# Second attention of a two-layer block: latent query rows projected while the 64 best keys are picked, and the two heads of a pair taken apart

### What is the reference?

```python
# The second block, shortened. b = 4 batches, s = 256 tokens, H = 16 heads
qr = _rmsnorm(hidden_states @ q_a_w.T, q_a_ln_w)                 # rank 192
q_nope, q_pe = (qr @ q_b_w.T).reshape(b, s, H, 128 + 64) split   # q_pe gets _rope
c_kv, k_pe = hidden_states @ kv_a_w.T split at 64                # k_pe gets _rope, one for all heads
k_nope, v = (_rmsnorm(c_kv, kv_a_ln_w) @ kv_b_w.T) split         # per head
iq = (qr @ idx_wq_b_w.T).reshape(b, s, 16, 128)                  # first 64 get _rope
ik = _layernorm(hidden_states @ idx_wk_w.T, ...)                 # first 64 get _rope
iw = hidden_states @ idx_wproj_w.T * 16 ** -0.5
idx_scores = einsum('bqh,bhqk->bqk', iw, relu(einsum('bqhd,bkd->bhqk', iq, ik)))
idx_scores = where(causal, idx_scores, -inf)
_, top_idx = top_k(idx_scores, 64)                               # the 64 best keys of each query
allowed = keep(top_idx) & causal
scores = einsum('bqhd,bkhd->bhqk', [q_nope, q_pe], [k_nope, k_pe]) * 192 ** -0.5
attn = softmax(where(allowed, scores, -1e9))
out = einsum('bhqk,bkhd->bqhd', attn, v) @ o_w.T
# ahead of it: a gated recurrence, a first attention (16 heads), an FFN with rounded weights
# behind it: a gate, and a gated FFN whose three weights are made ternary by their mean |w|
```

### What does the change do?

- The rows of a pair are projected in two ways. Its 128 latent rows (64 of each head) are one projection for each half of the tokens, with the absorbed weights read in place; its 128 rotary rows are another. Each pair so takes four groups of five matmuls, as before, and the latent ones of all eight pairs stand ahead of the attention loop: pair 0's where a head's rows were projected before, those of pairs 1 to 7 in the picking. ScalarE copies the results into `qlat`, which lies where `gtok` and `yhi`, `ylo` are free, and applies the scale.
- In the attention loop a projection stands in steps with even `s` only. Instead of one addition GpSimd does two on 64 partitions each and two copies that join `qlat` to the turned rows. The rotary rows of a pair are stored with the heads swapped, and a second copy of the keys with swapped halves (`kct2`) serves head b.
- A step's order on TensorE is: turn head a, scores of head a, projection, turn head b, scores of head b, output, values. Head b's scores wait for head b's own exp alone, head a's for head a's.
- Of the ternary work on the third weight, the rounding, the two clips and GpSimd's last operation stand in the attention loop. The scales are taken after picking rounds 0, 4 and 7, not 0, 3 and 6.
- The loads of the third and fourth index weights are issued ahead of the tables and the first FFN weight (1.5 MB together).

```diff
@@ -237,7 +239,9 @@
         wt = [i2(f"wt{k}", [P, 2048], F32R) for k in range(3)]
         uround = i2("uround", [P, 2048])
         ones1 = i2("ones1", [P, P])
-        iqa = [iq, [i2(f"iq1{h}", [P, N]) for h in "ab"]]
+        lat_at = [base0 + 4 * N * p for p in range(4)] + [y_at + 4 * N * p for p in range(4)]
+        qlat = [Arena(at_)(f"qlat{p}", [P, N]) for p, at_ in enumerate(lat_at)]
+        iqa = [(qq[x][0], qlat[PAIRS - 2 + x]) for x in range(2)]
         j1 = Arena(R0)
@@ -463,31 +474,33 @@
                 sp.wait_ge(f_hi2, 4 * w + 4)
                 sp.dma_start(ikt2[0:HR, cols], ikt[HR:P, cols]).then_inc(in_k2, 16)
                 sp.dma_start(ikt2[HR:P, cols], ikt[0:HR, cols]).then_inc(in_k2, 16)
+                sp.dma_start(kct2[0:HR, cols], kct[HR:P, cols]).then_inc(in_kc2, 16)
+                sp.dma_start(kct2[HR:P, cols], kct[0:HR, cols]).then_inc(in_kc2, 16)
             barrier(sp, 3)
+            for x in range(2):
+                sp.wait_ge(q_wlo, x + 1)
+                sp.dma_start(wi[x][:, :, :], a["wi"][2 + x]).then_inc(in_q[x], 16)
             for t, n in ((tabc2, "tabc2"), (tabs2, "tabs2")):
                 sp.dma_start(t[:, :], a[n]).then_inc(in_i2, 16)
             sp.dma_start(ust[:, :], a["w3"][0]).then_inc(in_u, 16)
-            with sp.Fori(0, PAIRS - 1) as i:
+            with sp.Fori(1, PAIRS - 1) as i:
                 for x in range(2):
                     sp.wait_ge(q_wlo, i * 2 + (x + 1))
                     sp.dma_start(wi[x][:, :, :], a["wi"][bass.ds(i * 2 + (2 + x), 1), :, :, :].rearrange("a p k n -> (a p) k n")).then_inc(in_q[x], 16)
-            def attention_weights(i):
...
-            attention_weights(0)
+            def rotary_weights(p):
+                sp.wait_ge(q_wlo, H - 1 + p if p < 2 else rot_at(p - 2) + 1)
+                sp.dma_start(wi[p % 2][:, :, :], a["wq1"][p]).then_inc(in_q[p % 2], 16)
+            for p in range(3):
+                rotary_weights(p)
             for k in range(1, 3):
                 sp.wait_ge(j_round, k)
-                if k == 1:
-                    attention_weights(1)
                 sp.dma_start(ust[:, :], a["w3"][k]).then_inc(in_u, 16)
-            for i in range(2, PAIRS):
-                attention_weights(i)
+            for p in range(3, PAIRS):
+                rotary_weights(p)
             barrier(sp, 4)
             for x in range(2):
                 sp.sem_inc(j_out[x], 16)
@@ -688,12 +701,39 @@
                     gp.wait_ge(q_scores, m * 4)
                 gp.tensor_tensor(iqa[x][0][:, w * HALF:(w + 1) * HALF], ish[w][:, :], it1[w][:, :], ALU.add).then_inc(q_ready, 1)
-            def rope_first(h, w):
...
+            def rope_a(p, w):
+                gp.wait_ge(q_front, QF + 4 * p + 2 * w + 2)
                 ch.step(gp.tensor_tensor(ish[w][:, :], ish[w][:, :], tabs2[:, :], ALU.mult))
...
+                if p > 1:
+                    gp.wait_ge(a_scores, 8 * (p - 1))
+                else:
+                    gp.wait_ge(q_scores, 4 * PAIRS + 4 * p)
+                cols, low, high = slice(w * HALF, (w + 1) * HALF), slice(0, HR), slice(HR, P)
+                ch.step(gp.tensor_tensor(qq[p % 2][1][low, cols], ish[w][low, :], it1[w][low, :], ALU.add))
+                ch.step(gp.tensor_tensor(qq[p % 2][0][high, cols], ish[w][high, :], it1[w][high, :], ALU.add))
+                gp.wait_ge(q_plain, 2 * PAIRS + 2 * p + w + 1)
+                ch.step(gp.tensor_copy(qq[p % 2][0][low, cols], qlat[p][low, cols]))
+                gp.tensor_copy(qq[p % 2][1][high, cols], qlat[p][high, cols]).then_inc(q_ready, 1)
+                gp.wait_ge(q_ready, QR0 + 2 * p + w + 1)
+            def split_lat(p):
+                x = (p + 1) % 2
+                whole = wabs[:, :, p * P:(p + 1) * P]
+                gp.wait_ge(q_chunk, 2 * (H + p))
+                ch.step(gp.tensor_copy(wihi[x][:, :, :], whole))
+                gp.tensor_tensor(wilo[x][:, :, :], whole, wihi[x][:, :, :].bitcast(F32), ALU.subtract).then_inc(q_wlo, 1)
+            def split_rot(p):
+                x = p % 2
+                gp.wait_ge(q_whi, H + 1 + p)
+                gp.tensor_tensor(wilo[x][:, :, :], wi[x][:, :, :], wihi[x][:, :, :].bitcast(F32), ALU.subtract).then_inc(q_wlo, 1)
+            def up_ternary(k):
+                gp.wait_ge(j_clip, 2 * k + 2)
+                gp.tensor_scalar(wt[k][:, :], uround[:, :], -1.0, 1.0, ALU.mult, ALU.add).then_inc(j_tern, 1)
             gp.wait_ge(in_i, 32)
             for w in range(2):
@@ -708,36 +748,29 @@
                     rope_i(m, 1 - x, 1)
                     split_q(i * 4 + (2 * x + 5), 1)
                 ch.close(3)
-            for w in range(2):
-                rope_i(PAIRS - 1, 1, w)
-                split_q(H + w, w)
+            rope_i(PAIRS - 1, 1, 0)
+            split_rot(0)
+            rope_i(PAIRS - 1, 1, 1)
+            split_lat(0)
             gp.wait_ge(in_i2, 32)
-            for h in range(2):
-                for w in range(2):
-                    rope_first(h, w)
-            split_q(H + 2, 0)
-            split_q(H + 3, 1)
-            for k in range(3):
...
-            def rope_a(p, h, w):
...
+            split_lat(1)
+            rope_a(0, 0)
+            split_lat(2)
+            rope_a(0, 1)
+            for p in range(3, PAIRS):
+                split_lat(p)
+            up_ternary(0)
+            split_rot(1)
+            up_ternary(1)
             for p in range(PAIRS):
                 for s in range(4):
-                    if p < PAIRS - 1:
-                        rope_a(p + 1, s % 2, s // 2)
-                    if s >= 2 and p < PAIRS - 2:
-                        split_q(H + 2 * (p + 2) + s - 2, s - 2)
+                    if p < PAIRS - 1 and s % 2 == 0:
+                        rope_a(p + 1, s // 2)
+                    if s == 3 and p < PAIRS - 2:
+                        split_rot(p + 2)
+                    if p == 4 and s == 1:
+                        up_ternary(2)
             gp.drain().then_inc(phase, 1)
@@ -1095,18 +1126,18 @@
             for b in range(B):
                 act.activation(iwp[b % 2 * HR:(b % 2 + 1) * HR, b // 2, :], iw[HR:P, 2 * b, :], ACT.Copy)
             barrier(act, 3)
-            act.sem_inc(q_abs, 1)
-            def stage_q(m, x):
...
+            def split_rot(p):
+                act.wait_ge(in_q[p % 2], 8 * H + 16 * (p // 2) + 16)
+                act.wait_ge(q_chunk, 2 * rot_at(p) - 2)
+                act.activation(wihi[p % 2][:, :, :], wi[p % 2][:, :, :], ACT.Copy).then_inc(q_whi, 1)
+            def lat_copy(p, w):
+                act.wait_ge(q_chunk, 2 * lat_at_(p) + w + 1)
+                if p >= PAIRS - 2:
+                    act.wait_ge(q_scores, 4 * PAIRS + 4)
+                act.activation(qlat[p][:, w * HALF:(w + 1) * HALF], chunk_bank[w][:, :], ACT.Copy, scale=QS1).then_inc(q_plain, 1)
             def relus(i, s):
                 act.wait_ge(q_scores, i * 4 + (s + 5))
@@ -1146,28 +1177,45 @@
                     act.wait_ge(j_tern, k)
                 act.activation(uround[:, :], ust[:, :], ACT.Copy, bias=MAGIC, scale=wrec[:, 2 + k:3 + k]).then_inc(j_round, 1)
-                act.wait_ge(j_round, k + 1)
-                act.activation(uround[:, :], uround[:, :], ACT.Relu, bias=clipc[:, 0:1]).then_inc(j_clip, 1)
-                act.wait_ge(j_clip, 2 * k + 1)
-                act.activation(uround[:, :], uround[:, :], ACT.Relu, bias=clipc[:, 1:2], scale=-1.0).then_inc(j_clip, 1)
+            def weight_clip(k, n):
+                if n == 0:
+                    act.wait_ge(j_round, k + 1)
+                    act.activation(uround[:, :], uround[:, :], ACT.Relu, bias=clipc[:, 0:1]).then_inc(j_clip, 1)
+                else:
+                    act.wait_ge(j_clip, 2 * k + 1)
+                    act.activation(uround[:, :], uround[:, :], ACT.Relu, bias=clipc[:, 1:2], scale=-1.0).then_inc(j_clip, 1)
+            def lat_copies(p):
+                for w in range(2):
+                    lat_copy(p, w)
             for s in range(4):
                 relus(PAIRS - 2, s)
                 if s == 1:
-                    stage_q(0, 0)
+                    split_rot(0)
                 if s >= 2:
                     plain_copy(PAIRS - 1, 1, s - 2)
-            stage_q(1, 1)
             for s in range(4):
                 relus(PAIRS - 1, s)
+                if s >= 2:
+                    lat_copy(0, s - 2)
             weight_abs(0)
-            for k in range(3):
-                if k:
-                    weight_abs(k)
-                weight_round(k)
-                if k == 0:
-                    stage_q(2, 0)
-                    stage_q(3, 1)
+            lat_copies(1)
+            weight_round(0)
+            lat_copies(2)
+            weight_clip(0, 0)
+            lat_copies(3)
+            weight_clip(0, 1)
+            lat_copies(4)
+            weight_abs(1)
+            lat_copies(5)
+            lat_copies(6)
+            weight_round(1)
+            lat_copies(7)
```

(116 more changed lines are left out.)

28 lines of the change are left out of this document (1 added, 27 removed).

### What does the profiler show before the change?

One profiled execution on the slowest core, in us unless ns is written; L12 is line 12 of the kernel. 1 busy time (PEld: TensorE's weight loads), 2 busy tenths in 40 slices (PEclk: granted clock), 3 DMA queues, 4 the chain that ended last, 5 costly groups with the idle time before them and its releaser, 6 DMA issues.

```text
span 1011.5 us, 14340 instructions
## 1 busy us (share of the span) xinstructions
PE 879.5 (87%) x4693; PEld 648.6 (64%) x4696; DVE 678.9 (67%) x1496; ACT 574.1 (57%) x1459; POOL 420.9 (42%) x366
## 2 busy tenths in 40 slices
PE   4898798998899899999968775999706999999797
PEld 2556677886688777887724574666404767767586
DVE  7784987677875887532358655566796666666555
ACT  2325455656465555656758755344366777777653
POOL 0013747346454656340038733765621554554000
PEclk9999999999999999999989976999956999999999
DMA  6101000100101000040050011200020000000000
GB/s 223 31 1 37 16 27 17 37 27 1 27 16 48 17 27 17 1 162 0 1 221 1 1 32 32 84 26 18 4 94 1 6 7 6 6 6 2 1 16 26
DMA packets 16257, 33.42 MB, mean 33 GB/s; under 512 B 5952, under 2 KB 9280, under 8 KB 15168
## 3 DMA queue, kind: packets, MB, share of 16 engines
q1 hardware_dynamic: 16192, 32.60, 9.7%
HBM read 31.03 MB, written 1.05 MB: 32 GB/s over the span
## 4 chain that ended last, share of the span: by engine, by line
PE 65%; DVE 21%; ACT 7%; POOL 3%; issue 2%; DVEq 1%; ACTq 1%; DMA 0%; SPq 0%; POOLq 0%
PE ps L1853 8%; PE ps L2202 4%; PE ps L1883 4%; PE ps L1846 4%; PE ps L2168 4%; PE ps L1868 3%; PE ps L2237 3%; PE ps L2291 3%; PE ps L1910 3%; PE ps L2143 3%; PE ps L2210 2%; DVE df L1302 2%; PE ps L1926 2%; PE ps L1887 2%; PE ps L2139 2%
## 5 line engine op out<-in xcount | busy, mean ns | idle before, releaser
L1853 PE MATMUL ps<-yhi,whi 128*128 128x512 f32 x192 | 88.1, 459 | 15.0 <-DVEq L1320 8.6
L1853 PE MATMUL ps<-yhi,wlo 128*128 128x512 f32 x192 | 77.2, 402 | 0.0
L1853 PE MATMUL ps<-ylo,whi 128*128 128x512 f32 x192 | 76.7, 399 | 0.0
L1178 ACT ACTIVATE p<-ps,negm 128x128 f32<-128x128 f32 (+1 forms) x128 | 53.0, 424 | 40.6 <-DVE negm L1743 40.6
L728 POOL TENSOR_TENSOR ish<-ish,tabs 128x512 f32<-128x512 f32 x28 | 35.7, 1274 | 88.2 <-DVE ish L1762 88.2
L549 POOL TENSOR_TENSOR rshq<-rshq,tabqs 128x512 f32<-128x512 f32 x16 | 20.5, 1283 | 118.0 <-DVE rshq L1319 118.0
L1743 DVE TENSOR_REDUCE negm<-ps 128x1 f32<-128x128 f32 (+1 forms) x128 | 39.7, 353 | 43.4 <-PE ps L2204 43.4
L520 POOL TENSOR_TENSOR nf<-nf,nb 128x256 f32<-128x256 f32 x24 | 22.9, 954 | 106.5 <-DVE db L1276 106.5
L1868 PE MATMUL ps<-wo,ot 128*128 128x256 f32 x256 | 60.7, 380 | 0.7 <-ACT ot L820 0.7
L815 ACT ACTIVATE pta<-ps 128x512 f32<-128x512 f32 x32 | 19.2, 599 | 71.7 <-PE ps L1897 71.6
L1302 DVE RECIPROCAL df<-df 128x256 f32<-128x256 f32 x32 | 56.1, 1752 | 1.1
(11 more groups left out here) (344 smaller groups left out, 2843.3 us busy)
## 6 DMA issues: line engine op xcount, KB each, us to landing
wst<-in_wset SPq DMA_DIRECT2D x16, 384.0 KB, 3.1
hw<-in_hw SPq DMA_DIRECT2D x1, 4608.0 KB, 14.9
ust<-in_w SPq DMA_DIRECT2D x3, 1024.0 KB, 5.1
wvst<-in_wv SPq DMA_DIRECT2D x4, 512.0 KB, 3.8
wo<-in_wo SPq DMA_DIRECT2D x8, 256.0 KB, 2.6
wtern<-in_w SPq DMA_DIRECT2D x2, 1024.0 KB, 5.9
wi<-in_wi SPq DMA_DIRECT2D x16, 128.0 KB, 2.1
kt<-in_kt SPq DMA_DIRECT2D x4, 256.0 KB, 4.3
```

The lines of the kernel that those rows point to most:

```text
L1178: act.activation(p1[h][:, cols], score_bank[h][:, cols], ACT.Exp, bias=negm1[h][:, q:q + 1], accum_out=sums1[h][:, q:q + 1]).then_inc(a_ex ...
L1853: last = pe.matmul(out_[:, :], wt[x][:, c, mt * P:(mt + 1) * P], yt[:, c, w * HALF:(w + 1) * HALF], start=(m == 0), stop=(m == 5))
```

### How fast was the old version?

| what | value |
|---|---|
| time, median of 3 runs | 1009.94 us (1009.45 to 1012.12) |
| the profiled execution | 1013.26 us, span 1011.5 us |
| TensorE busy, share of the span | 879.5 us, 87% |
| VectorE, ScalarE, GpSimd busy | 678.9, 574.1, 420.9 us |
| TensorE busy, 740 to 760 us (picking) | 1.17 of 20 us, granted clock 0.50 |
| VectorE and ScalarE busy, 740 to 760 us | 19.58 and 12.50 us |
| TensorE busy, 840 to 860 us (attention) | 20.00 of 20 us, granted clock 1.00 |
| VectorE and ScalarE busy, 840 to 860 us | 14.12 and 14.23 us |
| GpSimd busy, 840 to 860 us | 8.62 us |

### What happened to the run time?

About level: a run takes 0.39% less time than it did.

| what | before | changed |
|---|---|---|
| median | 1013.21 us (20 executions, 1009.45 to 1016.22) | 1009.86 us (20 executions, 1003.65 to 1015.66) |
| ratio, 95% interval | | 0.9961 [0.9942, 0.998] |
| profiled execution | 1013.26 us | 1003.89 us |

So the change brings 0.4%, some 4 us, where 20 us were forecast. The profiled execution of the changed kernel is one of its fastest; what the two traces say in microseconds is therefore more than what the medians say: their spans differ by 9.4 us, the medians by 3.4.

The account below looks back on a forecast made before the run. It took TensorE to bound attention steps with a projection, the softmax chain with heads in lockstep those without, VectorE the picking. Savings of 16.5 us (attention), 1.5 (picking) and 2 (index weights) made 20 us: 990 us, range 979 to 1001.

Parts of the forecast that it names:

- The step that failed: Second attention: fourteen steps that lose their projection go from 5.77 to 4.6 us, 16.4 us; those keeping it save nothing.
- The sum for the attention: Second attention: 16.4 us from fourteen steps plus 2.1 us from the last three, less 2 us, makes 16.5 us saved.
- The 2 us held back for the ternary work: Second attention: 2 us taken off the gain for steps that wait on ternary work moved into this stage.
- Heads apart: Second attention: one head's softmax runs under the other's scores, so a step without a projection takes 4.6 us, not 5.30.
- fewer projections alone: Second attention: removing projections without heads taking turns saves some 0.5 us per step that loses one, 7 us in all.
- The picking: Picking, VectorE's chain: two front pieces of 2.56 us go, but the first weight total waits behind a latent projection; 1.5 us saved.
- the feared chain of waits: Picking: waits through TensorE, ScalarE and GpSimd lengthen it by 25 us, giving about 1015 us; slower had chance 0.04.
- Index weights first: Start of the index stage: index weights loaded ahead of 1.5 MB of other data may save some 2 us.

### Why was the prediction wrong?

It was wrong in size: 20 us less were forecast (990 us, 979 to 1001), and about 4 us less were measured, 1009.86 against 1013.21 us, ratio 0.9961. The direction was right.

**The step that failed** is a term that the forecast put at nothing. Fourteen steps of the attention lose their projection and fourteen keep it. The first were said to go from 5.77 to 4.6 us; they took 4.76 us, so this held nearly. The second were left at 5.77 us without asking whether their weights would be ready. In the changed kernel they were not, each time that a new pair's weights were due: four such steps took 7.7 us and two 9.3 and 9.4, where the others took 5.73. TensorE waited six times, 10.3 us in all, for the lower part of the next pair's rotary weights. GpSimd makes it in 0.72 us, but behind a join that has grown from two instructions (2.6 us) to five (5.5 us). A pair of heads took 22.9 us, nearly the 23.1 of before.

The main cause is this order on GpSimd. With the weights' split (ScalarE's rounding and GpSimd's subtraction) ahead of the join, and nothing else different, the kernel took 992.09 us, 17.3 us less than the changed kernel beside it (1009.36) and 1.9% less than before (ratio 0.9809). A pair then took 20.97 us. Two more runs show that GpSimd's place decides. With ScalarE's rounding moved alone the waits stayed at 10.3 us, the attention took the same 175.3 us, and the kernel took 1005.75 us, its interval overlapping the changed kernel's. With two copies left out of the join, the order as it was, the waits fell to 3.6 us and the kernel took 999.17 us.

**Lost to the clock.** A wait could also cost TensorE its clock. Behind a wait of 1.74 us that ended at 790.4 us the granted clock was 0.52 and 0.63 in the windows from 792 to 796 us, and that pair took 24.2 us and not 23.0. It happened behind two of six waits in each of two traces; these are the steps of 9.3 and 9.4 us. The Trainium skill (TensorE: Matmul & The Clock Gate, Part 1) gives the clock gate two states, 1.2 and 2.4 GHz; the windows agree, their 0.52 being nearly all at the lower one. In the kernel with the early split the clock stayed at 1.00 from 780 to 940 us. The six waiting steps of the first trace are together 15.2 us longer than six of 5.73 us, and the steps right behind the two low-clock ones are 0.9 us shorter than usual; that makes 14.3 of the 14.4 us by which the early split shortens the attention, waits and low clock together. The 20 executions of the changed kernel spread over 12 us, and those with a low mean clock tend to be the long ones (0.966 at 1003.65 us, 0.945 at 1015.66). In ten more the tie is loose (0.961 at 1010.87 us, 0.958 at 1004.06). Where the longest lost their time was not traced.

**The sizes, once the wait is gone.** The sum for the attention was 16.5 us; with the early split it fell from 180.0 to 160.9 us, 19.1. A step with a projection took 5.73 us there, one without 4.76 (4.6 was said), and the last three 4.27 (4.6 was said). The 2 us held back for the ternary work moved into the attention were not needed.

**Heads apart: right.** The forecast said that without projections the lockstep of the two heads would hold a step at 5.3 us. With the early split and the heads together again the kernel took 1004.71 us, 12.6 more; two steps, one with a projection, took 11.1 us and not 10.49, and the last steps 5.30 and not 4.27. With the heads apart in the kernel before, and nothing else, it took 1007.17 us, ratio 0.9954, since 28 steps stayed bound by TensorE at 5.73 us. In the attention the whole change with the early split but the heads together brought 4.8 us (some 7 were said for fewer projections alone), the heads apart alone 3.7, and both 19.1. Each half of the idea needs the other.

**The picking: right in part.** 1.5 us were forecast. Two front pieces of VectorE, 2.56 us, left its chain ahead of the first maximum. What follows, from the first maximum to the first exp, took 39.0 us before and 38.0 in the first trace of the changed kernel, but 40.6 in its second and 40.3 in the kernel with the early split. So the picking gained 3.5 us in one execution and 1.0 to 1.3 in others. In the longer ones the feared chain of waits came, though at 2 to 3 us and not at 25: TensorE's latent projections ran at 0.50 of full clock for some of the way, ScalarE's weight work ended later behind them, and VectorE waited for the weight totals.

**Index weights first: nothing.** 2 us were forecast. From the first index matmul to the end of the last accumulation were 97.6 us before (to 727.53) and 97.7 after (to 726.27); five more traces with the new order of loads have 96.7 to 97.9. TensorE's wait at the start of the stage grew from 3.2 to 4.0 us. In the kernel before, ScalarE did wait 7.7 us for these weights, but TensorE had projection matmuls to run in the meantime, at the low clock at first. In the changed kernel ScalarE waits 6.7 us at the same place, now for those matmuls.

### What carries over to other kernels?

When an engine gets longer work in a loop, list what else stands behind it in that engine's program, and who waits for that; here a 0.72 us task behind a 5.5 us one took back 17.3 us of some 21, and putting the short one ahead returned them. Short work that the bottleneck engine waits for goes ahead of long work whose result is needed later. When a sum takes work out of some steps, ask also what the steps that keep it will wait for. Taking work off a full engine pays only if the chain beside it is shortened too, so measure a step that lacks the work already, as the last steps of a loop often do.

### What did the runs show of the hardware?

- GpSimd's time for an addition did not fall with the partitions: 1.27 us for 128x512, 1.26 and 1.40 us for 64x512. Two half additions took 2.66 us, about twice one whole one. The Trainium skill (GPSIMD Engine Reference, 3.1 Elementwise — side-by-side cycle accounting) counts about 2.6 cycles per element of a row at 1.2 GHz for two inputs; 512 elements would make 1.11 us by it, an estimate, and the trace has 1.26 to 1.40 us.
- A 64x512 copy took 0.60 to 0.62 us on GpSimd, half of an addition of the same shape or less.
- TensorE's granted clock fell behind a wait of only 1.74 us, with the engine busy for 2.23 of the 4 us from 786 to 790, to 0.52 and 0.63 in the windows from 792 to 796 us. It did not fall behind every wait of the same length: two of six in each of two traces.
- A 64x128 VectorE operation on the mask took 1.79 us instead of 0.22 and ended at 762.62 us, as GpSimd's 128x2048 operation (760.65 to 762.56) ended. That the one held the other back was not tested.
